# Small sums moved from GpSimd to ScalarE and VectorE in a fused state-space and FFN block

**Trace summary.** One profiled execution on the slowest core, in us unless ns is written; L12 is line 12 of the kernel. 1 busy time (PEld: TensorE's weight loads), 2 busy tenths in 40 slices (PEclk: granted clock), 3 DMA queues, 4 the chain that ended last, 5 costly groups with the idle time before them and its releaser, 6 DMA issues. The chain is left out here.

```text
span 2332.2 us, 33155 instructions
## 1 busy us (share of the span) xinstructions
PE 1932.4 (83%) x11490; PEld 1583.6 (68%) x11490; DVE 1900.5 (81%) x3365; ACT 1648.8 (71%) x3022; POOL 2097.3 (90%) x1509
## 2 busy tenths in 40 slices
PE   4676988888888888888888898888889888888787
PEld 2555676766767676676777777677676767667676
DVE  4878879798888879888887887879888887888861
ACT  4464776768677686877778687776868777686555
POOL 1799999999999999999999999999999999999960
PEclk8787999999999999999999999999999999999899
DMA  2304031040402104040220404013040401304000
GB/s 79 146 1 155 1 127 38 9 156 1 146 19 98 67 1 164 1 146 19 74 91 1 156 9 146 19 56 109 1 146 19 142 23 43 122 1 146 19 1 18
DMA packets 71545, 158.29 MB, mean 68 GB/s; under 512 B 11601, under 2 KB 37713, under 8 KB 71121
## 3 DMA queue, kind: packets, MB, share of 16 engines
q1 hardware_dynamic: 71376, 156.18, 19.4%
HBM read 146.71 MB, written 9.44 MB: 67 GB/s over the span
## 5 line engine op out<-in xcount | busy, mean ns | idle before, releaser
L1591 POOL TENSOR_TENSOR ring<-ws_sb,bcb 128x1024 f32<-128x1024 f32 x448 | 1057.6, 2367 | 9.6 <-DMA bcb<-rows 9.6
L1598 POOL TENSOR_TENSOR ring<-ring,bcb 128x1024 f32<-128x1024 f32 x368 | 869.0, 2363 | 52.3 <-DVE state L1246 52.0
L907 ACT ACTIVATE psum_da<-dt,a_sb 128x512 f32<-128x512 f32 x896 | 594.4, 685 | 280.7 <-DVE ring L1234 223.2
L1234 DVE TENSOR_TENSOR_SCAN ring<-psum_da,state,ring 128x512 f32<-128x512 f32 x532 | 652.2, 1267 | 25.4 <-ACT psum_da L907 22.3
L608 PE MATMUL psum_y<-ident,ring 128*128 128x128 f32 x4096 | 540.0, 280 | 73.2 <-POOL ring L1598 72.1
L608 PEld LDWEIGHTS psum_y<-ident,ring 128*128 128x128 f32 x4096 | 481.7, 144 | 144.1 <-POOL ring L1598 94.2
L1234 DVE TENSOR_TENSOR_SCAN psum_da<-psum_da,state,ring 128x512 f32<-128x512 f32 x252 | 324.0, 1286 | 49.1 <-POOL ring L1591 46.6
L652 PE MATMUL psum_f<-h_t,w_sb 128*128 128x256 f32 x1000 | 247.6, 395 | 22.9 <-DVE ws_sb L1283 11.0
L662 PE MATMUL psum_f<-w_sb,wide 128*128 128x257 f32 x960 | 225.7, 385 | 18.5 <-ACT wide L1050 18.5
L652 PEld LDWEIGHTS psum_f<-h_t,w_sb 128*128 128x128 f32 x1000 | 187.4, 196 | 63.2 <-DVE ws_sb L1283 13.7
L662 PEld LDWEIGHTS psum_f<-w_sb,wide 128*128 128x128 f32 x960 | 178.1, 192 | 44.7 <-ACT wide L1050 22.0
(11 more groups left out here) (235 smaller groups left out, 3057.9 us busy)
## 6 DMA issues: line engine op xcount, KB each, us to landing
bcb<-rows SPq DMA_DIRECT2D x224, 512.0 KB, 5.6
x_in<-x SPq DMA_DIRECT2D x17, 512.0 KB, 5.3
bcb<-rows SPq DMA_DIRECT2D x32, 256.0 KB, 4.2
x<-x SPq DMA_DIRECT2D x15, 512.0 KB, 3.8
out<-x SPq DMA_DIRECT2D x15, 512.0 KB, 2.8
w_sb<-w SPq DMA_DIRECT2D x2, 1024.0 KB, 9.5
w_in_sb<-w_in SPq DMA_DIRECT2D x1, 1024.0 KB, 5.6
rows<-rows_sb SPq DMA_DIRECT2D x16, 64.0 KB, 1.6
```

What stands on the lines that cost most here:

```text
L907: e.activation(dst, dt_of(c, m), ACT.Exp, scale=a_sb[:, m, 2 * i + a:2 * i + a + 1]).then_inc(s_da, 1)
L1234: e.tensor_tensor_scan(dst, in0, in1, 0.0 if first(c) else state[:, m, n:n + 1], ALU.mult, ALU.add).then_inc(s_scan, 1)
L1591: e.tensor_tensor(ring[:, p % RING, :, :], wb, bcb[:, 2 * i:2 * i + 2, 0, :], ALU.mult).then_inc(s_u, 1)
L1598: e.tensor_tensor(ring[:, p % RING, :, :], ring[:, p % RING, :, :], bcb[:, 2 * i:2 * i + 2, 1, :], ALU.mult).then_inc(s_p_pool, 1)
```

**Old kernel.**

| | us |
|---|---|
| time, median of 3 runs (2329.17 to 2332.02) | 2330.99 |
| the profiled execution, its own time | 2334.04 |
| its span | 2332.2 |
| GpSimd (POOL) busy | 2097.3 |
| TensorE (PE) busy | 1932.4 |
| VectorE (DVE) busy | 1900.5 |
| ScalarE (ACT) busy | 1648.8 |
| ScalarE's wait at L883 for GpSimd's variance | 65.8 |
| mean granted TensorE clock, of full speed | 0.945 |

**Computes.**

```
xz = x_normed @ W_in.T ; x_path = silu(first half), z = second half
ssm = x_path @ W_x.T                        # 16 B, 16 C, dt_in, lam_in per token
Bn = rmsnorm(B_raw + B_bias) ; Cn = rmsnorm(C_raw + C_bias)    # mean of squares over 16 states
dt = softplus(dt_in * W_dt + b_dt) ; lam = sigmoid(lam_in)
Br, Cr = rope(Bn), rope(Cn)                 # angles from the cumulated mean of dt
u = (1 - lam)*dt*dA*Bx_prev + lam*dt*Bx     # Bx = Br * x_path, dA = exp(A*dt)
h[t] = dA[t]*h[t-1] + u[t] ; y[t] = sum over 16 states of h[t]*C[t]
x = x + layernorm((y + x_path*D) * silu(z) @ W_out.T)
h = gelu(layer_norm(x) @ w1q.T + b1)        # 1024 hidden
x = x + layernorm(layer_norm(h) @ w2q.T + b2)   # needs the variance of h over its 1024
```

**Modification.** 1 - lambda was made by GpSimd as (1 + exp(lam))^-1; it becomes exp(-softplus(lam)), both by ScalarE. The variance of the FFN's hidden values was put together by three GpSimd operations; ScalarE makes it by a square and two Relu with scale -1 and the mean of squares as bias. The two sums over the 16 states, trees of adds on GpSimd, become one VectorE reduction each, the second with its negation. `DVE_PAIRS` and the step tables get other entries.

```diff
-DVE_PAIRS = ((3, 4), (6,), (2, 4, 5, 6), (1, 5))
+DVE_PAIRS = ((3, 4), (6,), (1, 4, 5), (1, 5))
...
-    "om": -9, "bc": -15, "scale_bc": -12, "angles": -13, "rope": -11, "hid0": 57, "hid1": 66,
+    "bc": -17, "scale_bc": -12, "angles": -12, "rope": -10,
...
             def hidden_factors(c, half):
-                w.wait_ge(s_hid_var, 2 * c + half + 1)
+                w.wait_ge(s_var["hidden"], 2 * c + half + 1)
+                step(e.activation(nmr2[:, 0, sl], mv2[:, sl, 0], ACT.Square))
+                after_step()
+                for j in range(2 * half, 2 * half + 2):
+                    ins = e.activation(nmr2[:, 0, j:j + 1], nmr2[:, 0, j:j + 1], ACT.Relu, scale=-1.0, bias=mv2[:, j, 1:2])
+                step(ins)
+                after_step()
...
+                e.activation(lam_e[:, :], ssm[:, :, 2 * NS + 1], ACT.Softplus).then_inc(s_lam, 1)
                 e.preload_act_table_set(SCAN_TABLE)
...
-            def lam_exp(c):
-                e.activation(lam_e[:, :], ssm[:, :, 2 * NS + 1], ACT.Exp).then_inc(s_lam, 1)
+            def one_minus_lambda(c):
+                w.wait_ge(s_lam, c + 1)
+                e.activation(om[:, :], lam_e[:, :], ACT.Exp, scale=-1.0).then_inc(s_om, 1)
...
+            def sum_squares(c):
+                w.wait_ge(s_bc_sq, c + 1)
+                w.wait_ge(s_rms, c)
+                e.tensor_reduce(ms[:, :, :], bc_sq[:, :, :, :].rearrange("p j n a -> p j a n"), AX, ALU.add
+                                ).then_inc(s_ms, 1)
+            def sum_products(c):
+                w.wait_ge(s_rows, c + 1)
+                e.tensor_reduce(ncb[:, 1:NJ + 1], bc_sq[:, :, :, 0], AX, ALU.add, negate=True).then_inc(s_ncb, 1)
...
-            def hidden_var(c, half):
-            def one_minus_lambda(c):
-                step(e.tensor_scalar(om[:, :], lam_e[:, :], 1.0, None, ALU.add))
-                e.tensor_tensor(om[:, :], om[:, :], minus_one[:, :], ALU.pow).then_inc(s_om, 1)
-            def sum_states(out_, part):
...
-                while n > 1:
-                    step(e.tensor_tensor(bc_sq[:, :, 0:n, :], bc_sq[:, :, 0:n, :], bc_sq[:, :, n:2 * n, :], ALU.add))
...
-                sum_states(cb[:, :].unsqueeze(2), lambda lo, hi: bc_sq[:, :, lo:hi, 0])
-                e.tensor_scalar(ncb[:, 1:NJ + 1], cb[:, :], -1.0, None, ALU.mult).then_inc(s_rows, 1)
+                w.wait_ge(s_ms, c + 1)
+                e.tensor_tensor(bc_sq[:, :, :, 0], made[:, :, :, 0], made[:, :, :, 1], ALU.mult).then_inc(s_rows, 1)
```

More of the change, by code:

```diff
@@ L20 @@
 SCAN_TABLE = "natural_log_exp_and_others"
-DVE_PAIRS = ((3, 4), (6,), (2, 4, 5, 6), (1, 5))
+DVE_PAIRS = ((3, 4), (6,), (1, 4, 5), (1, 5))
 FILLS = (
[4 rows of a table removed]
-    ("px3", -19, 3), ("prep_w", -20, 2), ("prep_bias", -11, 3), ("prep_mean", 3, 3), ("r34", -18, 0), ("dtp", -16, 0),
[4 rows of a table removed]
[4 rows of a table added]
+    ("px3", -21, 1), ("prep_w", -20, 2), ("prep_bias", -11, 3), ("prep_mean", 1, 3), ("r34", -18, 0), ("dtp", -16, 0),
[4 rows of a table added]
 )
@@ L43 @@
 PE_AT = {
-    "dn0": (54, 54, 55), "dn1": (62, 64, 65), "sq0": 56, "sq1": 66,
+    "dn0": (54, 54, 55), "dn1": (62, 64, 65), "sq0": 58, "sq1": 65,
 }
@@ L47 @@
     "ssm_rows": -17, "fac_x": -23, "fac_bc": -12, "fac_attn": 42, "fac_ffn": 46, "fac_hid0": 58, "fac_hid1": 67,
-    "fac_last0": 58, "fac_last1": 68, "norm_x": -23, "move_x": -21, "silu_x": -18, "lam": -11, "turned": -13,
[3 rows of a table removed]
+    "fac_last0": 58, "fac_last1": 69, "norm_x": -23, "move_x": -21, "silu_x": -18, "lam": -8, "turned": -13,
[3 rows of a table added]
     "sq1": 66,
@@ L54 @@
 DVE_AT = {
-    "nmr_x": -23, "nmr_ffn": 46, "x_stats": -23, "ssm": -16, "sums": -12, "cum": -12, "lambda": -7, "w0": -6,
-    "q0": -1, "w1": 2, "q1": 4, "w2": 7, "q2": 7, "w3": 17, "q3": 18, "blast": 24, "attn_sum": 43, "hid0": 57,
-    "hid_out0": 58, "hid1": 67, "hid_out1": 68, "last_sum0": 58, "last_sum1": 70,
+    "nmr_x": -23, "nmr_ffn": 46, "x_stats": -24, "ssm": -16, "squares": -14, "cb": -8, "sums": -12, "cum": -12,
+    "lambda": -7, "w0": -6, "q0": -2, "w1": 1, "q1": 5, "w2": 7, "q2": 8, "w3": 17, "q3": 19, "blast": 23,
+    "attn_sum": 44, "hid0": 58, "hid_out0": 58, "hid1": 67, "hid_out1": 68, "last_sum0": 59, "last_sum1": 70,
 }
 POOL_AT = {
-    "om": -9, "bc": -15, "scale_bc": -12, "angles": -13, "rope": -11, "hid0": 57, "hid1": 66,
+    "bc": -17, "scale_bc": -12, "angles": -12, "rope": -10,
 }
@@ L65 @@
 SP_AT = {
-    "x": -25, "rows": -10, "pieces": -8, "blast": 20, "res": 47, "out": 77,
+    "x": -23, "rows": -17, "pieces": -10, "blast": 19, "res": 47, "out": 77,
 }
@@ L172, in block_kernel @@
         bc_sq = sb("bc_sq", [P, NJ, NS, 2])
-        cb = sb("cb", [P, NJ])
         ms = sb("ms", [P, NJ, 2])
@@ L183, in block_kernel @@
         om = sb("om", [P, NJ])
-        minus_one = sb("minus_one", [P, NJ])
         eps_sb = sb("eps_sb", [P, 3])
@@ L244, in block_kernel @@
         s_nmr = {n: semaphore("s_nmr_" + n) for n in ("x", "ffn")}
-        s_hid_var, s_ms, s_rms = semaphore("s_hid_var"), semaphore("s_ms"), semaphore("s_rms")
+        s_ms, s_rms = semaphore("s_ms"), semaphore("s_rms")
         s_om, s_before = semaphore("s_om"), semaphore("s_before")
@@ L249, in block_kernel @@
         s_lam, s_ang, s_sin = semaphore("s_lam"), semaphore("s_ang"), semaphore("s_sin")
-        s_bc, s_rows, s_bcols, s_diag = semaphore("s_bc"), semaphore("s_rows"), semaphore("s_bcols"), semaphore("s_diag")
+        s_bc, s_bc_sq, s_ncb = semaphore("s_bc"), semaphore("s_bc_sq"), semaphore("s_ncb")
+        s_rows, s_bcols, s_diag = semaphore("s_rows"), semaphore("s_bcols"), semaphore("s_diag")
         s_blast = semaphore("s_blast")
@@ L541, in shift_ncb @@
             def shift_ncb(c):
-                w.wait_ge(s_rows, c + 1)
+                w.wait_ge(s_ncb, c + 1)
                 w.wait_ge(s_static, 1)
@@ L876, in hidden_factors @@
             def hidden_factors(c, half):
-                _, _, rstd2, nmr2 = small["hidden"]
+                _, mv2, rstd2, nmr2 = small["hidden"]
                 sl = slice(2 * half, 2 * half + 2)
-                w.wait_ge(s_hid_var, 2 * c + half + 1)
+                w.wait_ge(s_var["hidden"], 2 * c + half + 1)
[5 more added lines that the diff above has]
+                after_step()
                 if c:
@@ L991, in softplus @@
                 read(ins, "dtp", c)
+                wait_read(w, "ssm", c)
+                e.activation(lam_e[:, :], ssm[:, :, 2 * NS + 1], ACT.Softplus).then_inc(s_lam, 1)
                 e.preload_act_table_set(SCAN_TABLE)
@@ L1001, in move_h @@
                                       bias=ln1_b_sb[:, i:i + 1]), f"ht{i}", c)
-            def lam_exp(c):
-                wait_read(w, "ssm", c)
-                w.wait_ge(s_om, c)
-                e.activation(lam_e[:, :], ssm[:, :, 2 * NS + 1], ACT.Exp).then_inc(s_lam, 1)
+            def one_minus_lambda(c):
+                w.wait_ge(s_lam, c + 1)
+                if c:
+                    wait_read(w, "ncs", c - 1)
+                e.activation(om[:, :], lam_e[:, :], ACT.Exp, scale=-1.0).then_inc(s_om, 1)
             def move_dt(c):
@@ L1125, in scalar_program @@
                 for c in due(s, ACT_AT["lam"]):
-                    lam_exp(c)
+                    one_minus_lambda(c)
                 for c in due(s, ACT_AT["ssm_rows"]):
@@ L1385, in take_ssm @@
                 read(e.tensor_copy(ssm[:, :, :], ps[:, 0:NJ * NSSM].rearrange("p (j r) -> p j r", j=NJ)), "ssm", c)
+            def sum_squares(c):
[5 more added lines that the diff above has]
+                w.wait_ge(s_rows, c + 1)
+                w.wait_ge(s_static, 1)
+                if c:
+                    wait_full(w, "ncs", c - 1)
+                e.tensor_reduce(ncb[:, 1:NJ + 1], bc_sq[:, :, :, 0], AX, ALU.add, negate=True).then_inc(s_ncb, 1)
             def sums_dt(c):
@@ L1534, in vector_program @@
                     attn_sum(c)
+                for c in due(s, DVE_AT["squares"]):
+                    sum_squares(c)
+                for c in due(s, DVE_AT["cb"]):
+                    sum_products(c)
                 for c in due(s, DVE_AT["sums"]):
@@ L1599, in make_p @@
                                 ALU.mult).then_inc(s_p_pool, 1)
-            def hidden_var(c, half):
[L1602 to L1610, removed]
-            def one_minus_lambda(c):
-                w.wait_ge(s_lam, c + 1)
-                if c:
-                    wait_read(w, "ncs", c - 1)
-                step(e.tensor_scalar(om[:, :], lam_e[:, :], 1.0, None, ALU.add))
-                after_step()
-                e.tensor_tensor(om[:, :], om[:, :], minus_one[:, :], ALU.pow).then_inc(s_om, 1)
-            def sum_states(out_, part):
[L1622 to L1627, removed]
             def norm_bc(c):
@@ L1634, in norm_bc @@
                 w.wait_ge(s_bc, c + 1)
[L1635 to L1638, removed]
-                while n > 1:
```

(19 more changed lines are left out.)

**After the run.** New time over old: 0.9735, so faster.

The changed kernel takes 2268.40 us (2267.89 to 2269.85, four runs) against 2330.36 us before: a ratio of 0.9735, 95% interval 0.9718 to 0.9751, or 62 us less. The forecast was 2283 us, with a range from 2268 to 2303. The gain is 1.3 times the forecast one, and the time lies at the low edge of the range.

A forecast was written before the change was run, and what follows sets the result against it. GpSimd was taken to bound the steady part: 92 us removed less 38 us added gives 54 us net, so 2277 us; about 6 us more waiting makes 2283 us, range 2268 to 2303.

The forecast's parts named there:

- GpSimd sets the pace, and 92 us of its work and gaps go away: GpSimd's steady part: ten groups of small operations removed, 73.9 us of work and 18.2 us of idle time before them.
- The inner variance was counted as GpSimd's work, and ScalarE's wait for it as harmless: FFN hidden variance: its three operations counted among GpSimd's removed work; ScalarE no longer waits for it, 65.8 us before.
- The pair given back costs 38 us: `DVE_PAIRS` returns one pair per chunk to GpSimd: 16 wide multiplies of 2.36 us, 38 us added.
- GpSimd's waits rise by 6 us at the faster pace: With TensorE and VectorE near 88% of a chunk, GpSimd waits about 6 us more for states and row pieces.
- VectorE gets lighter by 15 us: VectorE loses multiplies and state copies, 27 us, and gains state reductions, 2.5 us, and reductions over the states, about 9.
- Start and end barely change: Kernel's start and end: the wait there is for pieces to land and for the FFN's halves, so little changes.

**Why the prediction was right, and by other sums than it gave.**

The direction was right, and so was the cause, small work taken from GpSimd; the time, 2268.4 us, came out 15 us under the forecast 2283, at the edge of the range. The sum behind the forecast was not what happened.

The main cause, with its numbers: two sets of small operations left GpSimd's list of wide multiplies. In the new order of steps, putting the tree sums over the states back on GpSimd costs 1.90% of the time of before (44 us, to 2316.3), and putting the three operations of the FFN's inner variance back costs 2.47% (58 us, to 2327.0). They add up to 4.37%. The new operations together, at the new steps and with the old pairs, are worth 1.0151 - 0.9710 = 4.41% (103 us). If the parts add, little is left for 1 - lambda, which was not run by itself; the intervals leave room for several us. TensorE's mean granted clock was 0.959 in the changed kernel, 0.938 with the trees put back and 0.947 with the variance put back, and what part of the two prices goes through it was not separated. This gain pays for the new order of steps, which by itself makes the kernel 1.5% (35 us) slower; with the new operations it makes it 2.0% (47 us) faster.

- **GpSimd sets the pace, and 92 us of its work and gaps go away: half right.** For the trees it held: their 43 us cost 44 to 48 us when put back, with GpSimd's waits nearly unchanged. As a price for everything it failed. With the same GpSimd work but the old steps the kernel took 2318.2 us, only 15 us under before: GpSimd's waits for states, for the cumulated dt and for freed buffers were 105.9 us there, against 22.4 in the changed kernel.

- **The inner variance was counted as GpSimd's work, and ScalarE's wait for it as harmless: this step failed.** The forecast named the wait of 65.8 us and set it aside because ScalarE was nowhere near its limit. Put back in the new order, the three operations occupy GpSimd for 18 us and cost 58. GpSimd comes to them only after the multiplies ahead of them; for up to 6.0 us at a time ScalarE makes no dA, and for up to 5.7 us VectorE makes no scans. GpSimd's wait for states then rises from 21.8 to 59.6 us. So the least busy of the four computing engines was on the path: it stood idle for 151.4 us at this one place, with its next dA behind the wait. The Trainium skill, page "PSUM — Partial Sum Buffer", section "Engine vs sequencer instructions", says that the queues of ScalarE, VectorE and GpSimd are strictly first in, first out; the trace with the variance put back agrees, with these 151.4 us. The 58 us are the price at the new steps, which the forecast did not look at: they put the first half's statistics and variance into the very step of ScalarE's use, one step later than before, and there ScalarE's wait is 81.5 us with the variance put back and was 3.2 us in the kernel before. When the kernel before was run with the new steps alone (2369.9 us), this wait of ScalarE grew from 65.8 to 157.8 us, nearly all of it at the first half.

- **The pair given back costs 38 us: this step failed.** With the old pairs in the changed kernel it took 2266.9 us, so the exchange, 38 us more for GpSimd and 23 us less for VectorE, cost between nothing and a few us. With the old pairs GpSimd is busy 37 us less, and its wait for the sines is 38.3 us instead of 6.7. The forecast priced GpSimd's side alone and VectorE's lighter work at nothing; which of the two is wrong, the run does not separate.

- **GpSimd's waits rise by 6 us at the faster pace: wrong in sign.** Its wait for states fell by 30 us and the one for the cumulated dt by 19; new waits of 14, 10 and 7 us (ssm, mean squares, sines) gave part of it back. The forecast left the new step tables out of the sum; they alone, with the old operations, made the kernel 35 us slower, and the new operations without them made it 15 us faster.

- **VectorE gets lighter by 15 us: wrong.** It got 7.9 us heavier. Multiplies, copies and reductions came out as forecast; one small scan over four columns grew by 25 us, from 5.7 to 31.0.

- **Start and end barely change: right**, +4.0 and -3.3 us.

The errors had opposite signs: 58 us where some 25 were counted for the variance, and next to nothing where 38 were charged for the pair, against new steps that by themselves cost 35 us and were counted at nothing. That the sum came near is partly luck. Which of the tables' entries bring the 47 us was not found: four of VectorE's, moved into the old steps, made the kernel 34 us slower instead of faster.

**What to carry to other kernels.**

A tiny operation on an engine with a full list waits for the list ahead of it, and its reader, which works in order, is held up with all that stands behind it; here an operation of 0.2 us began 3.0 us after its input was ready. Look for short operations with a long wait behind them, even if the waiting engine has time to spare. Let the reader make them itself, or try a step between the making and the use: ScalarE's wait was 3.2 us where the tables had such a step and 81.5 where they had none, though no run changed that entry alone. In a kernel laid out by step tables, an operation and its steps are one change: each half alone gave 15 us and minus 35 us, both together 62. An engine that is 91% busy need not set the pace everywhere: two kernels with the same GpSimd work took 2318 and 2268 us. Ask in which stretch its work is what others wait for, before work on it is given its full price.

**What the runs showed of the hardware.**

A scan over four columns on VectorE went from 357 to 1935 ns in the mean. Its group in the kernel after, and one occurrence on VectorE and on GpSimd in order of time, first after, then before:

```profile
L1422 DVE TENSOR_TENSOR_SCAN before<-ones,before,dt_sum 128x4 f32<-128x4 f32 x16 | 31.0, 1935 | 4.5 <-ACT dt_t L1025 4.0
```

```profile
694.68 2.46 DVE L1422 TENSOR_TENSOR_SCAN before<-ones,before,dt_sum 128x4 f32<-128x4 f32 x1
```

```profile
692.44 2.36 POOL L1626 TENSOR_TENSOR ring<-ring,bcb 128x1024 f32<-128x1024 f32 x1
694.76 2.35 POOL L1619 TENSOR_TENSOR ring<-ws_sb,bcb 128x1024 f32<-128x1024 f32 x1
```

```profile
708.05 0.41 DVE L1398 TENSOR_TENSOR_SCAN before<-ones,before,dt_sum 128x4 f32<-128x4 f32 x1
```

```profile
706.06 2.37 POOL L1598 TENSOR_TENSOR ring<-ring,bcb 128x1024 f32<-128x1024 f32 x1
```

The first ends at 697.14, within 0.03 us of the end of GpSimd's multiply (697.11), and the second at 708.46, 0.03 us behind the multiply that ends at 708.43. So it is in both kernels: 15 of the 16 scans after, and 11 of the 16 before, end within 0.05 us of the end of a wide multiply of GpSimd. Before, these 11 start when only about 0.4 us of the multiply is left, and take 0.39 to 0.48 us; the other five, with no wide multiply beside them, take 0.23 us. After, most start just ahead of a new multiply and take its whole length. Both of the scan's column operands, the ones and dt_sum, lie in SBUF; the wide scans and multiplies of VectorE in the steps take one from PSUM, and their means are the same in both kernels (681 ns for the multiply). The Trainium skill, page "SBUF — State Buffer", section "SBUF: two separate sides", says that a VectorE operation with two SBUF inputs and a GpSimd operation that reads SBUF take a shared pair of ports in turns, each for the whole of its instruction. The 2.46 us beside a multiply of 2.35 agree with that. The profile counts this as busy time of VectorE, 25 us more than before, so it shows in no list of waits, and it holds 1% of the chain of the changed kernel. With the new operations at the old steps its mean is 359 ns, and with the old operations at the new steps 410, so its length follows from where in a multiply both together put it. Whether it can be won back in the new order was not tried.
